# An attention layer with feed-forward on eight cores: V projected in column halves, one exponential wait for a double step, a table for VectorE's tail work, a bias as matmul rows

### What does this kernel compute?

```python
def attn(x, ln_gamma, ln_beta, w_qkv, b_qkv, w_out, b_out):   # x: 4 x 4096 x 1024 f32, 16 heads of 64
    h = (x - mean(x)) * rsqrt(var(x) + 1e-5) * ln_gamma + ln_beta
    q, k, v = heads(h @ w_qkv + b_qkv)
    attn = softmax(q @ k.T / 8)
    return x + (attn @ v) @ w_out + b_out

def ffn(x, Win, bin_, W1, b1, W2, b2, Wout, bout):            # M = 64, inner 16
    s = x @ Win + bin_
    h = relu(s[..., None] * W1 + b1)
    g = einsum('btmh,mh->btm', h, W2) + b2
    return g @ Wout + bout

x = layernorm(x + attn(x, ...))
x = layernorm(x + ffn(x, ...))
```

### What does the change do?

V projections: every 128 x 128 matmul becomes two, each with 64 token columns as weights, that write the two halves of the PSUM partitions. Waits: TensorE waits once for an exponential at the start of a double step, where it waited before each score tile and each weighting. Tail: VectorE's statistics and normalisations (`a`, `b`, `n`, `x`, `c`, `d`, `y`) and the residual with the bias (`r`) are given steps by a table, at most one for a step; the reciprocals and the scaling of a query tile move by three steps. The feed-forward's last bias, which GpSimd added to every tile, becomes three bf16 rows of the last weights against rows of ones. In phase 0 GpSimd normalises one tile of four. Also the small constants are loaded by other queues, and the order of the tail's units differs.

```diff
 values():
-                                ins = t.matmul(ps[:, blk * 128:blk * 128 + 128],
-                                               xhT(kc, o, o + 128), wq(p, 1, kc, 0, 128),
-                                               start=kc == 0, stop=kc == 7,
-                                               skip_group_check=True)
+                                for h in range(2):
+                                    ins = t.matmul(
+                                        ps[64 * h:64 * h + 64, blk * 128:blk * 128 + 128],
+                                        xhT(kc, o + 64 * h, o + 64 * h + 64),
+                                        wq(p, 1, kc, 0, 128), start=kc == 0, stop=kc == 7,
+                                        skip_group_check=True)
...
 scores(), weigh(), the loop of double steps on TensorE:
-                        if i >= 3:
-                            t.wait_ge(a_exp, i - 2)
...
-                        t.wait_ge(a_exp, i + 1)
...
                     for D in range(TOTAL + 1):
+
+                        t.wait_ge(a_exp, min(2 * D + 1, NIT * NKT))
...
 the order of the tail's units, and the table:
+    t, h = [[("T", s, tt, 0) for tt in range(4)] for s in range(3)], [
+        [("H", s, j, 0) for j in range(8)] for s in range(3)]
+    o, f = [half_tiles("O", s) for s in range(3)], [half_tiles("F", s) for s in range(3)]
+    sg = [(("S", s, 0, 0), ("G", s, 0, 0)) for s in range(3)]
+    u = o[0] + o[1][:3] + t[0][:2] + o[1][3:6] + t[0][2:] + [sg[0][0]] + h[0] + [sg[0][1]]
+    u += o[1][6:] + f[0] + t[1] + [sg[1][0]] + h[1][:5]
+    for k in range(3):
+        u += [o[2][k], h[1][5 + k]]
+    u += o[2][3:4] + [sg[1][1]]
+    u += o[2][4:6] + f[1][:2] + o[2][6:] + f[1][2:]
+    return u + t[2][:1] + [None] + t[2][1:3] + [None] + t[2][3:] + [sg[2][0]] + h[2] + [sg[2][1]] + f[2]
...
+def chore_steps():
...
+    def ready(c):
+        kind, s, tt = c
+        last = tt - tt % 2 + 1
+        if kind in "ab":
+            return unit["O", s, tt, "ab".index(kind)]
+        if kind in "cd":
+            return unit["F", s, tt, "cd".index(kind)]
+        if kind in "nx":
+            return at.get(("b", s, last), TOTAL) + 4 if kind == "n" else at.get(("n", s, tt), TOTAL)
+        if kind == "y":
+            return at.get(("d", s, last), TOTAL) + 4
+        return at.get(("y", s - 2, tt), TOTAL) + 9
...
+    for D in range(PHASE2, TOTAL):
+        now = [c for c in todo if ready(c) <= D]
+        if now:
+            c = min(now, key=due)
+            at[c] = D
+            todo.remove(c)
+    return at
...
 VectorE's loop of double steps:
-                        if D == PHASE2:
-                            tail(-1)
-                        elif D > PHASE2 and D % 4:
-                            tail(slot_at(D))
-                        if D >= RUN and D % RUN == 5:
+                        elif u:
+                            read_tail(u)
+                        if D in CHORE_AT:
+                            chore(CHORE_AT[D])
+
+                        if PHASE2 - 20 <= D < PHASE2 - 15:
+                            split_bias(D - (PHASE2 - 20))
+                        if D == PHASE2 - 15:
+                            v.memset(gT_sb[64:67, :], 1.0)
+                        if PHASE2 - 10 <= D < PHASE2 - 2:
+                            x_plus_bias((D - (PHASE2 - 10)) // 4, (D - (PHASE2 - 10)) % 4)
+                        if D >= RUN and D % RUN == 8:
                             reciprocals(D // RUN - 1)
-                        if D >= RUN and D % RUN == 11:
+                        if D >= RUN and D % RUN == 14:
                             finish(D // RUN - 1)
...
+                    def split_bias(k):
+
+                        part = parts_sb[:, (k // 2) * C:(k // 2 + 1) * C]
+                        if k == 0:
+                            v.wait_ge(t_m, MISC["V", 7, 7] + 1)
+                            v.memset(wfo_sb[64:128, :], 0.0)
+                            v.memset(gT_sb[64:128, :], 0.0)
+                            v.wait_ge(d_bf, 16)
+                        else:
+                            v.wait_ge(v_bf, k)
+                        if k % 2 == 0:
+                            v.tensor_copy(part, bffo_sb).then_inc(v_bf)
+                        else:
+                            v.tensor_tensor(bffo_sb, bffo_sb, part,
+                                            op=ALU.subtract).then_inc(v_bf)
...
 GpSimd:
-                    def add_bias(s, tts):
-                        for tt in tts:
-                            g.wait_ge(v_x2, 4 * s + tt + 1)
-                            g.tensor_tensor(utile(s, tt), utile(s, tt), bffobc_sb,
-                                            op=ALU.add).then_inc(g_b)
...
+                    g.wait_ge(v_bf, 5)
+                    for k in range(3):
+                        g.dma_start(out=wfo_sb[64 + k:65 + k, :],
+                                    in_=parts_sb[:, k * C:(k + 1) * C]).then_inc(d_wt, 16)
...
+                    def normalise(j):
+                        s8 = j % 8
+                        g.wait_ge(a_rstd, j // 2 + 1)
+                        if j >= 8:
+                            g.wait_ge(t_xt, 2 * (j // 4) - 2)
+                        g.tensor_scalar(
+                            xh_sb[:, s8 * C:(s8 + 1) * C], xtile_sb[:, s8 * C:(s8 + 1) * C],
+                            mv_sb[:, 2 * s8:2 * s8 + 1], rstd_sb[:, s8:s8 + 1],
+                            op0=ALU.subtract, op1=ALU.mult).then_inc(g_xh)
...
+                    for j in range(1, 32, 4):
+                        normalise(j)
```

More of the change, by code:

```diff
@@ L38, in group0, with normalised @@
     return 3 * n + r if n < 4 else 12 + 2 * (n - 4) + r
+def normalised(j):
+    g = (j + 3) // 4
+    return j + 1 - g, g
 def side_units():
@@ L61, in tail_units @@
 def tail_units():
[L64 to L83, removed]
+    def half_tiles(kind, s):
+        return [(kind, s, tt, nh) for tt in range(4) for nh in range(2)]
+    t, h = [[("T", s, tt, 0) for tt in range(4)] for s in range(3)], [
+        [("H", s, j, 0) for j in range(8)] for s in range(3)]
+    o, f = [half_tiles("O", s) for s in range(3)], [half_tiles("F", s) for s in range(3)]
@@ L86, in slot_at, with step_of @@
+    sg = [(("S", s, 0, 0), ("G", s, 0, 0)) for s in range(3)]
[6 more added lines that the diff above has]
+    return u + t[2][:1] + [None] + t[2][1:3] + [None] + t[2][3:] + [sg[2][0]] + h[2] + [sg[2][1]] + f[2]
 def slot_at(D):
     return 3 * ((D - PHASE2) // 4) + D % 4 - 1
+def step_of(k):
+    return PHASE2 + 4 * (k // 3) + 1 + k % 3
@@ new lines, in chore_steps, with due @@
+def chore_steps():
+    at = {}
+    unit = {u: step_of(k) for k, u in enumerate(TAIL) if u}
+    def ready(c):
[10 more added lines that the diff above has]
+        return at.get(("y", s - 2, tt), TOTAL) + 9
+    def due(c):
+        kind, s, tt = c
+        if kind in "nx":
+            return unit["T", s, tt, 0] - 1
+        if kind == "r":
+            return unit["O", s, tt, 0] - 1 if s < 3 else TOTAL + 9
+        return ready(c) + (4 if kind in "abcd" else 6)
+    todo = [(k, s, tt) for s in range(3) for tt in range(4) for k in "abnxcdy"]
+    todo += [("r", s, tt) for s in (2, 3) for tt in range(4)]
+    for D in range(PHASE2, TOTAL):
[5 more added lines that the diff above has]
+    return at
@@ L115 @@
 TAIL = tail_units()
-SLOT = {u: k for k, u in enumerate(TAIL)}
+SLOT = {u: k for k, u in enumerate(TAIL) if u}
+CHORE = chore_steps()
+CHORE_AT = {D: c for c, D in CHORE.items()}
 MISC = count_misc()
 D_MAX = [d for d in range(DSTEPS) if UNITS[d + (d % 4 == 0)] == ("B", 3, 0, 1) and d % 4][0]
[L122 to L129, removed]
 def build_nc():
@@ L177, in build_nc @@
         eps_ap, mln8_ap = pack_sb[:, 50:51], pack_sb[:, 51:52]
-        d_const = SEM("d_const")
+        d_const, d_pack = SEM("d_const"), SEM("d_pack")
         d_x = [SEM(f"d_x{i}") for i in range(8)]
@@ L216, in build_nc @@
             win_sb, w2b_sb = wq_sb[:, 2048:2560], wq_sb[:, 2560:3072]
-            rw1_sb, wfo_sb = wq_sb[0:64, 3072:4096], wq_sb[0:64, 4096:5120]
-            sT_sb, gT_sb = wq_sb[0:64, 5120:5632], wq_sb[0:64, 5632:6144]
-            stats2_sb = S1("stats2_sb", [128, 24], F32)
+            rw1_sb, sT_sb = wq_sb[0:64, 3072:4096], wq_sb[0:64, 5120:5632]
+            wfo_sb, gT_sb = wq_sb[:, 4096:5120], wq_sb[:, 5632:6144]
+            parts_sb = x2T_sb[0:1, 0:3 * C]
+            stats2_sb = S1("stats2_sb", [128, 96], F32)
             mv2_sb = S1("mv2_sb", [128, 32], F32)
@@ L246, in build_nc @@
             v_xt = SEM1("v_xt")
+            g_xh = SEM1("g_xh")
             t_g0, a_g0 = SEM1("t_g0"), SEM1("a_g0")
@@ L265, in build_nc @@
             d_last = [SEM1(f"d_last{i}") for i in range(4)]
-            v_xr, v_bn1, v_st1, a_ln1, a_rs1, v_x2, g_b = (
+            v_xr, v_bn1, v_st1, a_ln1, a_rs1, v_x2 = (
                 SEM1("v_xr"), SEM1("v_bn1"), SEM1("v_st1"), SEM1("a_ln1"), SEM1("a_rs1"),
-                SEM1("v_x2"), SEM1("g_b"))
```

(117 more changed lines are left out.)

54 lines of the change are left out of this document (9 added, 45 removed).

### Where does the old version spend its time?

The page is one execution under the profiler, slowest core; times in us unless marked ns, Lnnn a source line. Parts: engine busy times, 40 slices in busy tenths (PEclk is TensorE's granted clock), DMA queues, the critical chain, the costliest instruction groups (busy, mean ns, idle before and its releaser), DMA issues.

```text
span 1371.9 us, 29781 instructions; the slowest of 8 cores (1349.0 to 1371.9 us)
## 1 busy us (share of the span) xinstructions
PE 1171.9 (85%) x10898; PEld 480.3 (35%) x10912; DVE 566.3 (41%) x945; ACT 1122.5 (82%) x1190; POOL 97.8 (7%) x103
## 2 busy tenths in 40 slices
PE   1667999999899999999999999957787788878864
PEld 0444345335334434434434434412222223222221
DVE  6592232332233333333333233211265565565656
ACT  1345999999799999999999999969966889689933
POOL 1001000000100100100100000200012111021003
PEclk9998999999999999999999999989999989999985
DMA  9643101400500400400400000370002125025111
GB/s 247 154 142 74 13 10 32 71 10 10 93 10 10 94 10 10 94 10 10 87 18 10 3 14 8 60 186 9 9 9 63 70 61 203 9 70 194 40 40 61
DMA packets 72890, 79.79 MB, mean 58 GB/s; under 512 B 55729, under 2 KB 55858, under 8 KB 69682
## 3 DMA queue, kind: packets, MB, share of 16 engines
q0 software_dynamic: 36016, 49.81, 15.3%
q1 hardware_dynamic: 36160, 27.93, 7.7%
q10 hardware_dynamic: 578, 0.16, 0.1%
HBM read 65.43 MB, written 21.36 MB: 63 GB/s over the span
## 4 chain that ended last, share of the span: by engine, by line
PE 68%; DVE 10%; DMA 9%; issue 7%; ACT 6%; DVEq 0%; POOL 0%; SPq 0%; ACTq 0%; POOLq 0%
PE banks_ps L1064 15%; PE banks_ps L1081 15%; PE banks_ps L943 12%; PE banks_ps L955 9%; PE banks_ps L1048 8%; ACT PT_sb L886 6%; PE banks_ps L1092 3%; DMA wq_sb<-wqkv 3%; DMA zc_sb<-zd 2%; DMA zd<-zacc_sb 2%; DMA rd<-zr_sb 1%; DVE stats_sb L653 1%; DVE zacc_sb L603 1%; PE banks_ps L1008 1%; DVE stats_sb L654 1%
## 5 line engine op out<-in xcount | busy, mean ns | idle before, releaser
L886 ACT ACTIVATE PT_sb<-banks_ps,negB_sb 128x1024 bf16<-128x1024 f32 x1024 | 1051.7, 1132 | 119.0 <-PE banks_ps L1066 118.3
L1081 PE MATMUL banks_ps<-PT_sb,v_sb 128*64 128x512 bf16 x1024 | 322.7, 397 | 6.5 <-DVE pvs_sb L610 3.7
L1083 PE MATMUL banks_ps<-PT_sb,v_sb 128*64 128x512 bf16 x1024 | 322.9, 397 | 0.0
L1064 PE MATMUL banks_ps<-qT_sb,kT_sb 64*128 64x512 bf16 x768 | 238.3, 383 | 24.6 <-ACT PT_sb L886 23.3
L1066 PE MATMUL banks_ps<-qT_sb,kT_sb 64*128 64x512 bf16 x768 | 239.3, 384 | 0.0
L943 PE MATMUL banks_ps<-xhq_sb,wq_sb 128*64 128x512 bf16 x1536 | 200.4, 393 | 41.6 <-DVE xhq_sb L492 22.9
L1048 PE MATMUL banks_ps<-PT_sb,onesb_sb 128*32 128x512 bf16 x2048 | 138.7, 392 | 25.8 <-DVE zacc_sb L603 11.0
L1081 PEld LDWEIGHTS banks_ps<-PT_sb,v_sb 128*64 128x64 bf16 x1024 | 71.6, 108 | 206.4 <-issue 206.3
L943 PEld LDWEIGHTS banks_ps<-xhq_sb,wq_sb 128*64 128x64 bf16 x1536 | 93.4, 112 | 130.7 <-issue 82.5
L955 PE MATMUL banks_ps<-wq_sb,xhq_sb 128*128 128x128 bf16 x2048 | 132.5, 221 | 7.3 <-DVE zacc_sb L603 7.3
L955 PEld LDWEIGHTS banks_ps<-wq_sb,xhq_sb 128*128 128x128 bf16 x2048 | 115.9, 98 | 50.0 <-issue 50.0
(11 more groups left out here) (106 smaller groups left out, 833.8 us busy)
## 6 DMA issues: line engine op xcount, KB each, us to landing
PT_sb<-x SPq DMA_DIRECT2D x32, 512.0 KB, 5.6
zb_sb<-rd SPq DMA_DIRECT2D x64, 128.0 KB, 3.2
xhq_sb<-x POOLq DMA_DIRECT2D x16, 512.0 KB, 20.4
wq_sb<-wqkv POOLq DMA_DIRECT2D x24, 256.0 KB, 12.8
kv<-kT_sb POOLq DMA_DIRECT2D x6, 1024.0 KB, 5.0
kv<-v_sb POOLq DMA_DIRECT2D x6, 1024.0 KB, 9.5
kT_sb<-kv POOLq DMA_DIRECT2D x6, 1024.0 KB, 5.8
v_sb<-kv POOLq DMA_DIRECT2D x6, 1024.0 KB, 8.5
```

The lines of the kernel that those rows point to most:

```text
L886: s.activation(out=PT_sb[:, (i % 16) * 1024:(i % 16) * 1024 + 1024], in_=score_ps[:, (i % 3) * 1024:(i % 3) * 1024 + 1024], func=AF.Exp, b ...
L1064: t.matmul(score_ps[:, o:o + 512], kT_sb[0:64, k0:k0 + 128], q[0:64, :], start=True, stop=True)
L1081: t.matmul(pv_ps[0:64, :], v_sb[:, vc:vc + 64], PT_sb[:, pt:pt + 512], start=a, stop=b, skip_group_check=True)
L1083: ins = t.matmul(pv_ps[64:128, :], v_sb[:, vc + 64:vc + 128], PT_sb[:, pt + 512:pt + 1024], start=a, stop=b, skip_group_check=True)
```

### How fast was the old version?

| what | value |
|---|---|
| time, median of 3 | 1375.06 us (1374.24 to 1375.28) |
| the profiled execution | 1373.61 us, span 1371.9 us on the slowest core |
| spans of the eight cores | 1349.0 to 1371.9 us |
| TensorE matmul busy | 1171.9 us, 85% |
| TensorE weight loads busy | 480.3 us, 35% (overlaps the matmuls) |
| ScalarE busy | 1122.5 us, 82% |
| VectorE busy | 566.3 us, 41% |
| GpSimd busy | 97.8 us, 7% |

### What was expected?

TensorE was taken to bound the kernel up to about 1005 us, then to idle 58 us in the last 128 steps. V halves 5 + waits 7 + last steps 25 = 37 us off 1375, so 1338 us, range 1310 to 1368.

### What happened to the run time?

Faster: a run takes 3.1% less time than it did.

The changed kernel took 1332.49 us (1330.49 to 1333.57), the kernel before, run beside it, 1374.65 us: ratio 0.969 (0.968 to 0.971). Forecast were 1338 us. Some executions are several per cent longer, with four of the eight cores at a lower clock; all times here are of executions without that.

What follows compares the result with a forecast made beforehand.

Steps and rivals of the forecast that it cites:

- 25 us: Last 128 steps: removed bias additions and norm work spread by the table save 25 us, somewhat less than half of 58.
- 58 us in which TensorE idled: Window 1005 to 1325 us: TensorE busy 262 of 320 us, so 58 us idle; ScalarE idles 69 us.
- the wait of 2.26 us before the sums: Last 128 steps: TensorE waited 2.26 us on VectorE, its normalisation taking 2.06 us beside GpSimd's 3.20 us bias addition.
- That GpSimd's addition slows VectorE's normalisation: Last 128 steps: GpSimd's bias addition (3.20 us) runs beside VectorE's normalisation, which took 2.06 us; 12 additions go.
- the waits: Steps up to about 1005 us: dropping waits between the pairs saves 0.02 us in some 330 steps, 7 us.
- V in column halves: V projections: 0.04 us saved for each of 7 x 16 half units, 5 us.
- a K unit's: Half K unit, already in column halves, holds TensorE 0.96 us until the next scores; a half V unit 1.00 us.
- The feared slow weight loads: Rival, V halves: badly hidden weight loads, half V unit 1.35 us, 112 add 39 us, 1382 us; slower 0.13.
- the 12 booked: First 336 steps: 5 us for V in halves and 7 us for the dropped waits.
- The start: Layer norm at the start: a quarter of the normalising moves to GpSimd, where it can slow VectorE; nothing booked.

Runs made afterwards that it cites:

- all eight kernels: The kernels before and after and the six of the experiments; to the first exponential 123.8 to 125.4 us with the old start, 120.6 to 122.1 with the new.

### Why was the prediction right, and where its sum was not?

The time fell by about 42 us, 37 were forecast. The main cause is the work in VectorE's queue: VectorE now reads earlier what TensorE's units leave in the one PSUM bank that they share, and so frees it earlier. In the last 128 steps TensorE's waits for VectorE fell from 35.5 to 11.8 us. Three parts of that were told apart. With only the reciprocals and the scaling of a query tile three steps later, the kernel before went from 1375 to 1351 us (8.3 us in the first 336 steps, 9.1 in the last 128). With only GpSimd's bias additions left out it lost 8.8 us in the last 128 steps. With both, these steps took 308.7 us of the former 324.2, and the change's own 299.3 leave 9.4 us to the table and the new order of the units, which were not tried apart.

- The last 128 steps were given 25 us, out of 58 us in which TensorE idled, and lost 24.9. The size was right, the content only in part: the additions and the table were named, the later scaling, worth 9 us alone, was not. Nor do the parts have fixed prices. Leaving the additions out gave 8.8 us in the kernel before and 6.4 when the scaling was later; put back into the changed kernel they cost 14.4, there mostly through loads that GpSimd issued late behind them. Nor did all of it come out of the 58 us: TensorE's idle time fell by 12 us on the slowest cores, and up to 10 us came back through its clock (an estimate: it worked for 30.6 us at 1.2 GHz before and for 9.1 after), which the prediction had no term for.
- Two readings of the trace behind that term were off. The window 1005 to 1325 us is not that of the last 128 steps, which ran from 986 to 1308 us; there ScalarE idled 56 us, not 69; TensorE's 58 us hold in both. And the wait of 2.26 us before the sums, put down to the addition and the normalisation of 2.06 us beside it, ended at 1025.57 us, when that normalisation had just begun (1025.34). Ahead of the reading that ended it (L687) stood a normalisation and the next residual, neither of them slowed. What the addition made longer was the next wait, 3.08 us, through the slow normalisation and the scaling (L632) behind it:

```profile
1022.69 0.81 DVE L671 TENSOR_SCALAR xhq_sb<-xhq_sb,mv_sb,rstd_sb 128x1024 f32<-128x1024 f32 x1
1023.41 1.22 DVE L646 SCALAR_TENSOR_TENSOR xhq_sb<-xhq_sb 128x1024 f32<-128x1024 f32 x1
1024.73 0.69 DVE L687 TENSOR_TENSOR xhq_sb<-banks_ps,xhq_sb 128x512 f32<-128x512 f32 x1
...
1026.95 0.61 PE L1064 MATMUL banks_ps<-q_sb,kT_sb 64*128 64x512 bf16 x1
...
1028.26 2.66 POOL L421 TENSOR_TENSOR xhq_sb<-xhq_sb 128x1024 f32<-128x1024 f32 x1 [1.42 <-DVE xhq_sb L671]
1028.83 2.38 DVE L632 TENSOR_SCALAR attnT_sb<-pvs_sb,pack_sb 128x512 bf16<-128x512 f32 x1
1031.12 0.68 DVE L603 TENSOR_TENSOR zacc_sb<-banks_ps,zacc_sb 128x512 f32<-128x512 f32 x1
1032.06 0.61 PE L1100 MATMUL banks_ps<-ident_sb,wq_sb 128*128 128x128 bf16 x8 [3.08 <-DVE zacc_sb L603]
```

  The rows also show what a wait costs behind itself: after the idle 2.26 us the granted clock fell to 0.50 (1.2 GHz) at 1026.1 us, and a score matmul took 0.61 us instead of 0.39.
- That GpSimd's addition slows VectorE's normalisation held: such a normalisation to bf16 took 1.30 us on average with the additions and 0.81 without. Four of twelve began inside an addition and took 2.06 to 2.52 us. The Trainium skill's page "SBUF — State Buffer", in the section "SBUF: two separate sides", says that GpSimd and a VectorE operation of some kinds (in a two-port mode, or with two inputs in SBUF) contend for a port pair that the first of them holds for its whole instruction while the other is blocked. The trace agrees for the additions: each of the four ended 0.55 us after its addition. At the start it does not: two normalisations that began 1.5 and 3.1 us into GpSimd's own (3.77 and 4.84 us) took 0.80 and 0.81 us, while three of the 24 took 1.40 to 1.52.
- The term that failed is the waits: 7 us off in 330 steps, at 0.02 us for a wait, which no row shows. Steps with half Q and K units have the same 1.95 and 2.06 us with one wait as with four. And the one wait costs time: it holds the first scores of a step for an exponential that only the second ones need. With four waits put back into the changed kernel the first 336 steps took 728.9 us, not 732.8, and the kernel 1324 us.
- V in column halves was given 5 us, and brings 3.9 us (with whole matmuls put back the steps took 736.7 us). But the reason was another than a K unit's: the matmuls are no shorter (a half unit still takes 1.0 us), the switch from the weighting into the unit is, 0.21 to 0.23 us where it was 0.31, in eight half units of ten. The Trainium skill's page "TensorEngine Tiling (Array Packing)", under Key Properties, says that a change of the tiling mode drains TensorE. The trace fits that in part: the weighting writes column halves too, and V units followed it in 0.21 to 0.23 us only when they also wrote halves. But right behind a step of sums every K and V unit took 0.32 us, and half K units, which always wrote halves, took 0.30 us as first and 0.21 as second half. The feared slow weight loads did not come; 64 matmuls of a whole V unit keep the steps at 3.01 us, against 2.98.
- The first 336 steps lost 9.9 us, near the 12 booked, by luck: the later scaling's 8.3 us stood in no term of the sum and made up for the waits. The three sizes (8.3 for the scaling, 3.9 for V, -3.9 for the one wait) leave 1.6 us that were not followed.
- The start was booked at nothing and lost 4.8 us in these two traces, some 3 us over all eight kernels. A quarter of the normalising left VectorE's queue there, and its own pieces were hardly slowed: 841 ns on average, 799 before. TensorE's waits for the tiles that VectorE scales there fell from 22.9 to 18.5 us. The row of VectorE and then of GpSimd, from the first projection to the first exponential, after:

```profile
L523 DVE TENSOR_SCALAR attnT_sb<-PT_sb,mv_sb,rstd_sb 128x1024 bf16<-128x1024 f32 x18 | 15.1, 841 | 18.0 <-ACT rstd_sb L890 17.7
...
L421 POOL TENSOR_SCALAR attnT_sb<-PT_sb,mv_sb,rstd_sb 128x1024 bf16<-128x1024 f32 x6 | 26.5, 4411 | 53.5 <-ACT rstd_sb L890 53.5
```

and VectorE before:

```profile
L475 DVE TENSOR_SCALAR attnT_sb<-PT_sb,mv_sb,rstd_sb 128x1024 bf16<-128x1024 f32 x24 | 19.1, 799 | 18.5 <-ACT rstd_sb L815 18.5
```

That this part alone gives the gain was read from the traces and not tried; the constants' other queues changed with it. The 2.1 us that were lost behind the last exponential were not followed either; with four waits put back they were 0.4.

### What carries over to other kernels?

Where all units share one PSUM bank, look in the queue of the engine that reads it for work that stands ahead of the read and could be later: moving two operations by three steps gave 24 us here, more than every change to TensorE's own work. A bias that another engine adds can cost twice: it slowed VectorE's work beside it here, and in the changed kernel it held up the loads behind it in GpSimd's queue. As extra matmul rows it cost nothing that was seen: the matmul that carries them took 0.39 us with and without them. A wait is paid again in the clock behind it. Fewer waits are not faster in themselves: a wait merged with a later one holds back what needed only the earlier.

### What did the runs show of the hardware?

GpSimd took 4.41 us to normalise a 128 x 1024 tile to bf16, VectorE 0.84 us for such a tile; yet the start got shorter with one tile in four on GpSimd, and VectorE's statistics beside it took 0.64 and 0.67 us for a half tile before and after. A VectorE normalisation that began inside one of GpSimd's additions ended 0.55 us after it, a scaling 0.28 us after it. Removing three of four semaphore waits from a step in which TensorE is behind (half Q and K units, sums) changed its length by less than 0.01 us. Halving V's matmuls over the columns doubled their number to 4096 and left a whole unit at 1.91 us from its first matmul to the next scores, 1.89 with 32 whole matmuls.
